# Attention with LoRA and image tokens: the batches written out, the normalisation of x in single steps, the first stage in another order

**Profiler page.** How to read it: one execution, slowest core, us unless ns; L and a number is a source line. 1 busy time by engine, 2 the same in 40 slices (tenths; PEclk the granted TensorE clock), 3 DMA queues, 4 the chain that set the end, 5 groups by cost and what they waited for, 6 DMA issues and landing times. The chain is left out here.

```text
span 1917.1 us, 33199 instructions
## 1 busy us (share of the span) xinstructions
PE 1665.3 (87%) x11205; PEld 1489.1 (78%) x11206; DVE 998.7 (52%) x2258; ACT 794.5 (41%) x1800; POOL 654.1 (34%) x689
## 2 busy tenths in 40 slices
PE   6799999999999999999999998699059899999980
PEld 4798898898898898898898998477047788888760
DVE  5567667567667667667667666554411111112115
ACT  4365565565565565565565565322111111212110
POOL 4123233223232232232232233121657626525506
PEclk9799999999999999999999999799579999999995
DMA  6910010010010010010010000583353333123119
GB/s 224 314 56 9 7 43 9 7 43 9 7 43 9 7 43 9 7 43 9 7 42 9 9 9 8 164 280 96 97 178 137 132 137 137 70 105 140 36 55 290
DMA packets 78237, 145.23 MB, mean 76 GB/s; under 512 B 8496, under 2 KB 46016, under 8 KB 78064
## 3 DMA queue, kind: packets, MB, share of 16 engines
q1 hardware_dynamic: 66576, 99.88, 16.5%
q0 software_dynamic: 10944, 43.05, 6.5%
q10 hardware_dynamic: 576, 0.40, 0.1%
HBM read 93.50 MB, written 46.14 MB: 73 GB/s over the span
## 5 line engine op out<-in xcount | busy, mean ns | idle before, releaser
L544 POOL TENSOR_TENSOR prob<-ipa_exp,rsum 112x8 f32<-112x8 f32 x128 | 25.8, 201 | 786.9 <-DVE rsum L703 786.9
L1565 PE MATMUL ps_h<-w,x_slotsT 128*128 128x512 f32 x1152 | 275.9, 398 | 11.8 <-POOL w L1466 10.2
L678 DVE TENSOR_TENSOR pT_l<-ps_ring,pT_h 125x448 fp32r<-125x448 f32 x384 | 238.1, 621 | 74.5 <-ACT pT_h L597 74.4
L1565 PEld LDWEIGHTS ps_h<-w,x_slotsT 128*128 128x128 f32 x1152 | 218.3, 192 | 57.8 <-issue 10.9
L780 PE MATMUL ps_ring<-ident,prob 112*125 112x112 f32 x1536 | 233.9, 276 | 5.9 <-POOL prob L548 4.4
L548 POOL TENSOR_SCALAR prob<-prob,rsum 112x746 f32<-112x746 f32 x256 | 226.3, 897 | 0.0
L609 ACT ACTIVATE prob<-ps_s,nmax 112x746 f32<-112x746 f32 x256 | 226.0, 885 | 0.0
L780 PEld LDWEIGHTS ps_ring<-ident,prob 112*125 112x125 f32 x1536 | 212.0, 194 | 10.9 <-issue 6.5
L597 ACT CAST pT_h<-ps_ring 125x448 fp32r<-125x448 f32 x384 | 206.2, 538 | 17.4 <-PE ps_ring L780 9.1
L789 PE MATMUL ps_ring<-pT_h,V 125*128 125x224 f32 x768 | 183.8, 284 | 8.2 <-DVE pT_l L678 2.4
L805 PE MATMUL ps_s<-K,Q 64*112 64x376 f32 x1536 | 168.7, 353 | 18.4 <-issue 12.0
(11 more groups left out here) (204 smaller groups left out, 3421.8 us busy)
## 6 DMA issues: line engine op xcount, KB each, us to landing
stage<-in_L_ffn_c_fc POOLq DMA_DIRECT2D x6, 3072.0 KB, 11.3
slots_scratch<-zero SPq DMA_DIRECT2D x1, 15104.0 KB, 46.6
stage<-in_L_ffn_c_proj POOLq DMA_DIRECT2D x6, 1536.0 KB, 7.5
x_slots<-slots_scratch SPq DMA_DIRECT2D x34, 256.0 KB, 2.7
slots_scratch<-y SPq DMA_DIRECT2D x32, 256.0 KB, 2.0
oT_scratch<-oT SPq DMA_DIRECT2D x64, 112.0 KB, 2.3
o_raw<-oT_scratch SPq DMA_DIRECT2D x8, 896.0 KB, 9.3
stage<-in_L_ffn_c_fc SPq DMA_DIRECT2D x2, 3072.0 KB, 12.2
```

What stands on the lines that cost most here:

```text
L678: last = nc.vector.tensor_tensor(pT[1][at], ps[0:KC, 0:4 * TQ].rearrange("p (c n) -> p c n", c=4), pT[0][at].bitcast(F32), ALU.subtract)
L1565: mm = nc.tensor.matmul(ps_h[:, j], xT[:, a, c], W1[buf][:, m, c, j * 512:(j + 1) * 512], start=(n == 0), stop=(n == 3 * XC - 1))
```

**Old kernel.**

| | us |
|---|---|
| median of three runs | 1915.88 |
| profiled execution | 1918.68 |
| its span in the trace | 1917.1 |
| TensorE busy (matmul) | 1665.3 (87%) |
| VectorE busy | 998.7 (52%) |
| ScalarE busy | 794.5 (41%) |
| GpSimd busy | 654.1 (34%) |
| stretch 250 to 400 us: TensorE busy | 141.42 of 150, granted clock 0.95 |
| the same stretch: VectorE busy | 100.03 of 150 |

**Reference program.**

```python
def attention_part(x, context):            # x [8, 224, 512], context [8, 750, 384]
    x = layernorm(x)
    q_in = x @ Wq + lora(x, q_down, q_up, q_alpha)
    org_ctx, ipa_ctx = context[:, :-4], context[:, -4:]
    k_in = org_ctx @ Wk + lora(org_ctx, k_down, k_up, k_alpha)
    v_in = org_ctx @ Wv + lora(org_ctx, v_down, v_up, v_alpha)
    out = attention(q_in, k_in, v_in)      # 16 heads of 64, softmax
    out = out + attention(q_in, ipa_ctx @ Wk_ipa, ipa_ctx @ Wv_ipa)
    return out @ Wo + bo + lora(out, o_down, o_up, o_alpha)
x = x + attention_part(x, ctx_768)
x = x + expert_layer(layernorm(x))         # 8 experts, 2 of them for each token
```

**Patch.** The loop over seven batches becomes plain Python, so that every batch has its own instructions and its waits have constants. The normalisation of the next x, which stood as a block at the end of slot 11 on VectorE, is given out in 17 steps, one after each late item of slots 5 to 12. The two transposes of x move from slot 14, where the first query followed with one item between, to the end of slot 13. In the first stage the image values stand one product at a time in the first q pieces, the image keys in the last q and the v pieces; GpSimd rounds two of the three up matrices; GpSimd and VectorE share the low parts of v; the first context and x are loaded from ScalarE's queue; the down matrices are turned in two parts.

```diff
+        def by_pool(i):
+            return i < first_q or (i >= first_v and i % 2 == 0)
...
             load_weights("q")
+            sp.dma_start(wvi[:], dram["Wv_ipa"].rearrange("(c p) n -> p c n", p=P)).then_inc(wvi_loaded, 16)
             sp.dma_start(wki[:], dram["Wk_ipa"].rearrange("(c p) n -> p c n", p=P)).then_inc(wki_loaded, 16)
-            sp.dma_start(wvi[:], dram["Wv_ipa"].rearrange("(c p) n -> p c n", p=P)).then_inc(wvi_loaded, 16)
             load_weights("v")
-            for h in range(2):
-                for dst, rows in ctx_rows(ctx_raw, dram["ctx"][0], h):
-                    sp.dma_start(dst, rows).then_inc(ctx_loaded[h], 16)
-            sp.dma_start(x_raw[:], dram["x_pq"][0]).then_inc(x_loaded, 16)
...
+            pool.wait_ge(up_loaded, 3 * 16)
+            for n, j in enumerate((0, 2)):
+                for r in range(2):
+                    nc.gpsimd.tensor_scalar(up3[r * RANK:(r + 1) * RANK, j], up[:, j], 1.0, 1.0, ALU.mult, ALU.mult).then_inc(up_rounded, 1)
+                    pool.wait_ge(up_rounded, 2 * n + r + 1)
 
             for i, (k, c, n, _, s, _) in enumerate(pieces):
-                if k != "q":
+                if by_pool(i):
...
-            def up_highs(j):
-                for r in range(2):
-                    last = nc.scalar.copy(up3[r * RANK:(r + 1) * RANK, j], up[:, j])
-                last.then_inc(up_high, 1)
-
             act.wait_ge(up_loaded, 3 * 16)
-            up_highs(1)
-            act.wait_ge(down_turned, 1)
-            nc.scalar.copy(downT[:], ps_down[:, 0:DC, :]).then_inc(down_copied, 1)
-            up_highs(0)
-            up_highs(2)
+            for r in range(2):
+                last = nc.scalar.copy(up3[r * RANK:(r + 1) * RANK, 1], up[:, 1])
+            last.then_inc(up_high, 1)
+            for n, part in enumerate((keys_part, other_parts)):
+                act.wait_ge(down_turned, n + 1)
+                nc.scalar.copy(downT[:, part[0]:part[-1] + 1], ps_down[:, down_place(part[0]):down_place(part[-1]) + 1, :]).then_inc(down_copied, 1)
+            for h in range(2):
...
             for i, (k, c, n, _, s, _) in enumerate(pieces):
                 act.wait_ge(eff_done, i + 1)
                 nc.scalar.activation(split[k][0][:, c, n * 512:n * 512 + 512], raw[k][:, c, n * 512:n * 512 + 512],
                                      ACT.Copy, scale=s).then_inc(high_done, 1)
-                if i == first_v + 1:
-                    act.wait_ge(kipa_done, 1)
-                    nc.scalar.copy(kipa[:, :, 0, :], ps_i[:, 0:PAIRS * B * IPA].rearrange("p (s j) -> p s j", s=PAIRS)).then_inc(kipa_h, 1)
...
+            def image_values(i):
+                n, c = i // CC, i % CC
+                if i == 0:
+                    pe.wait_ge(ictx_copied, 1)
+                    pe.wait_ge(wvi_loaded, 16)
+                mm = nc.tensor.matmul(ps_v[:, n, :], ictxT[:, c, :], wvi[:, c, n * 512:n * 512 + 512],
+                                      start=(c == 0), stop=(c == CC - 1))
+                if i == 2 * CC - 1:
                     mm.then_inc(vipa_done, 1)
 
             for i, (k, c, n, dc, _, j) in enumerate(pieces):
                 if c == 0 and n == 0:
                     pe.wait_ge(up_split, "kqv".index(k) + 1)
+                if i == first_q:
+                    pe.wait_ge(down_copied, 2)
                 if i >= 2:
                     pe.wait_ge(eff_done, i - 1)
                 nc.tensor.matmul(ps_w[:, i % 2, :], downT[:, dc, :], up3[:, j, n * 512:n * 512 + 512],
                                  start=True, stop=True).then_inc(lora_done, 1)
                 if i == first_q - 2:
                     turn_ictx()
-                if first_q <= i < first_q + PAIRS:
-                    image_keys(i - first_q)
-                if i == first_v + 1:
-                    for m in range(2):
-                        image_values(m)
+                if first_q <= i < first_q + 2 * CC:
+                    image_values(i - first_q)
+                if first_v - 2 <= i < first_v - 2 + PAIRS:
+                    image_keys(i - (first_v - 2))
...
         made.append(now(out(PAIRS - 3) + turn(u, 0) + query(PAIRS - 1) + turn(u, 1)) + then(ctx[0:2]) + now(turn(u, 2)) + then(ctx[2:4]))
         u += 1
-        made.append(then(ctx[4:6] + v0[:1]) + now(turn(u, 0)) + then(key(0, 0)) + now(turn(u, 1)) + then(key(0, 1)) + now(turn(u, 2)))
+        made.append(then(ctx[4:6] + v0[:1]) + now(turn(u, 0)) + then(key(0, 0)) + now(turn(u, 1)) + then(key(0, 1)) + now(turn(u, 2)) + then(xs))
         u += 1
-        made.append(now(out(PAIRS - 2) + turn(u, 0)) + then(xs) + now(turn(u, 1)) + then(query(0)) + now(turn(u, 2)) + then(v0[1:2]))
+        made.append(now(out(PAIRS - 2) + turn(u, 0)) + then(query(0)) + now(turn(u, 1)) + then(v0[1:2]) + now(turn(u, 2)))
...
 def inverse_roots(nc, dve, variance, root, stepped, count):
 
     x, y, t = root[:, 0], root[:, 1], root[:, 2]
+
     nc.vector.tensor_scalar(t, variance, EPS, None, ALU.add).then_inc(stepped, 1)
+    yield
     dve.wait_ge(stepped, count + 1)
     nc.vector.tensor_scalar(x.bitcast(I32), t.bitcast(I32), 1, None, ALU.logical_shift_right).then_inc(stepped, 1)
...
-    dve.wait_ge(stepped, count + 3)
+    yield
     for n in range(ROOTS):
+        dve.wait_ge(stepped, count + (3 + 3 * n))
         nc.vector.tensor_tensor(y, x, x, ALU.mult).then_inc(stepped, 1)
...
         nc.vector.scalar_tensor_tensor(out=x, in0=y, scalar=1.5, in1=x, op0=ALU.add, op1=ALU.mult).then_inc(stepped, 1)
-        dve.wait_ge(stepped, count + (6 + 3 * n))
+        yield
+    dve.wait_ge(stepped, count + (3 + 3 * ROOTS))
...
-        def each_batch(engine, first, body):
+        def each_batch(first, body):
 
             first()
-            with engine.Fori(0, B - 1) as b:
-                body(b, False)
-            body(B - 1, True)
+            for b in range(B):
+                body(b, b == B - 1)
...
                     nc.vector.bn_stats(bn[:, q], x_raw[:, q]).then_inc(x_measured, 1)
+                    yield
                 dve.wait_ge(x_measured, b * MEASURES + QT)
                 dve.sem_inc(passed, 1)
                 for q in range(QT):
                     nc.vector.bn_aggr(mv[:, q], bn[:, q]).then_inc(x_measured, 1)
+                yield
                 dve.wait_ge(x_measured, b * MEASURES + 2 * QT)
-                inverse_roots(nc, dve, mv[:, :, 1], root, x_measured, b * MEASURES + 2 * QT)
+                yield from inverse_roots(nc, dve, mv[:, :, 1], root, x_measured, b * MEASURES + 2 * QT)
                 for q in range(QT):
-                    last = nc.vector.tensor_scalar(x_raw[:, q, :], x_raw[:, q, :], mv[:, q, 0:1], root[:, 0, q:q + 1], ALU.subtract, ALU.mult)
-                last.then_inc(x_normed, 1)
+                    nc.vector.tensor_scalar(x_raw[:, q, :], x_raw[:, q, :], mv[:, q, 0:1], root[:, 0, q:q + 1], ALU.subtract, ALU.mult).then_inc(x_normed, 1)
+                    yield
...
+                normed = iter(()) if last else norm_x(b + 1)
                 for u in range(UNITS):
                     items, more, nxt = slot(b, u, last)
                     i = 2 if u % 2 == 0 else 3
@@ -717,11 +735,13 @@
                     low(items[:i])
                     if more:
                         sums_inverted(*nxt)
-                    low(items[i:])
-                    if u == 11 and not last:
-                        norm_x(b + 1)
-
-            each_batch(dve, first, body)
+                    for item in items[i:]:
+                        low([item])
+                        if 5 <= u < UNITS - 3:
+                            next(normed, None)
+                assert next(normed, "done") == "done"
...
-                            pe.wait_ge(x_normed, b + 1)
+                            pe.wait_ge(x_normed, b * QT + QT)
```

More of the change, by code:

```diff
@@ L117, in prepare @@
         up_high = sem("up_high")
+        up_rounded = sem("up_rounded")
         up_split = sem("up_split")
@@ L129, in prepare @@
         high_done = sem("high_done")
-        q_split = sem("q_split")
         low_done = sem("low_done")
@@ L139, in prepare, with down_place @@
         vipa_split = sem("vipa_split")
-        pieces = [("k", c, n, XC + c, 1.0, 1) for c in range(CC) for n in range(2)]
-        pieces += [("q", c, n, c, SCALE, 0) for c in range(XC) for n in range(2)]
+        pieces = [("k", c, n, c, 1.0, 1) for c in range(CC) for n in range(2)]
+        pieces += [("q", c, n, CC + c, SCALE, 0) for c in range(XC) for n in range(2)]
         pieces += [("v", c, n, XC + CC + c, 1.0, 2) for c in range(CC) for n in range(2)]
         first_q, first_v = 2 * CC, 2 * CC + 2 * XC
+        keys_part, other_parts = range(CC), range(CC, DC)
+        def down_place(c):
+            return c if c < CC else c + 1
+        def by_pool(i):
+            return i < first_q or (i >= first_v and i % 2 == 0)
         block = ctx.enter_context(nc.Block())
@@ L150, in load_weights @@
```

(86 more changed lines are left out.)

**Outcome.** Run time went down by 3.0%.

The changed kernel takes 1861.34 us (median of 4 runs, 1860.02 to 1862.23) against 1916.76 us for the kernel before in the same session: ratio 0.9703, interval 0.9683 to 0.9724, so 55.4 us faster. The forecast was 1841 us, 20 us too low but inside its range, near the upper end. The span in the trace goes from 1917.1 to 1859.6 us.

What follows compares the result with a forecast made beforehand. TensorE was taken to set the attention's time. Waits of 49.9 us, 20 us of lowered clock and 5 us net in the first stage made about 75 us: 1915.9 - 75 = 1841 us, range 1824 to 1864.

Steps and rivals of the forecast that it cites:

- The three waits would go: TensorE's waits at batch turns: 28.8 us before context transposes, 12.0 issue before scores, 9.1 before first query; sum 49.9 us.
- The single steps find room beside the drains: Attention: x normalisation in single steps between drains finds room on VectorE, busy for only two thirds of a batch.
- small new waits: Small new waits of VectorE would eat into the gain of about 75 us; no size given.
- The clock gives back 20 us over all batches: TensorE's granted clock after gaps at batch turns: seven times 2.0 and six times 1.0 us give 20 us more.
- the long wait: TensorE's wait before the context transposes, 28.8 us in seven pieces, while VectorE normalises x at the end of slot 11.
- the jump: The loop's jump back between batches: six issue gaps before the scores, 12.0 us, none once written out.
- the wait before the first query: At the batch turn TensorE waits for the x drain directly ahead of query 0: 9.1 us in seven pieces.
- Attention in sum: TensorE in the attention: 49.9 us of waits gone, plus 20 us more from the clock.
- The first stage would start the attention 5 us sooner: First stage: image values go forward into the q pieces, image-key products stand among the last v pieces; 5 us net.
- Longer straight code would not stall the engines: Attention: instruction stalls of 10 us or more per batch, ending near 1925 us, given little chance; slower overall 0.03.
- Two premises: Straight attention program about eight times as long; instructions executed nearly the same.

**Why the prediction was right in its direction and 20 us too low.**

The main cause of the gain: at the turn from batch to batch TensorE no longer waits for the long block on VectorE, for the jump of the loop and for the drain of x, and without those gaps its clock falls once over six batches where it fell twelve times. Over these six batches TensorE is idle for 30.4 us less (52.3 to 21.9) and needs 25.5 us less for the same matmuls (805.0 to 779.5), 55.9 us together; a batch takes 133.6 us and not 142.9.

- **The three waits would go, 49.9 us.** Right: none is left at the seven turns. Each is tied to its part by undoing it alone. With the block put back the kernel took 1882.9 us and a wait of 4.0 us per batch stood there again; with the loop put back 1885.2 us and six gaps of 12.2 us in all; with the transposes of x put back 1886.0 us and 7.7 us of waits over six batches.
- **The single steps find room beside the drains.** This step failed: VectorE had room on average, two thirds busy, but a step just ahead of the last drain of a slot (the copy of turned probabilities out of PSUM) delays the output product that needs it. That cost TensorE 18.2 us of waits over six batches, 23.1 over the attention; the prediction named small new waits and put nothing in the sum for them. With the block back it was 3.1 us over six batches. The steps were not the same work as the block either: one that takes 0.16 us in the block took 1.48 us as a single step, and ended when an operation of GpSimd beside it ended. It stands ahead of a wait of 1.68 us in each batch, the largest piece of the 18.2; that GpSimd holds it up is read from the times and was not tried.
- **The clock gives back 20 us over all batches.** Too small: 25.5 us over six batches alone. The sum had priced two stretches of one turn, 2.0 us behind the long wait and 1.0 us behind the jump, and nothing behind the wait before the first query. In the kernel before the lowered clock went on behind the two that were priced (0.88 from 907 to 911 us and from 944 to 950 us), and it fell behind the wait before the first query too, in three of six turns (0.55 from 208 to 210 us).
- **Attention in sum.** 70 us were forecast, 66.4 came (1.1 + 55.9 + 9.4 over three stretches of the trace, the last of which holds the later stages too), but through two errors against each other: new waits left out, clock priced too low.
- **The first stage would start the attention 5 us sooner.** Wrong, and the largest part of the miss: it starts 8.9 us later, 60.3 us after 51.4. The step had weighed the order of the image products and passed over the loads moved to ScalarE's queue. ScalarE is held for 18.8 us while it issues seven loads, and every weight piece needs its high part from it. With only the loads put back on SyncE's queue the attention starts at 45.1 us, 6.3 sooner than in the kernel before, and the kernel takes 1848.4 us against 1861.3. So the stage without the moved loads came out near the forecast (6.3 us against 5), and the loads were the step left out; which of the other parts brings the 6.3 us is not shown. The Trainium skill's page "Perfetto Trace Analysis", section "DMA Instruction — HWDGE (DVE, Sync)", says that the issuing sequencer is free for its next instruction only once the descriptors are generated; this trace agrees, with 16.53 us for six loads and 3.10 us for the seventh.
- **Longer straight code would not stall the engines.** Right: no issue gap is left in TensorE's waits in the six batches, and the jump was the stall, about 2.0 us each time. Two premises were off without harm: the code of the batches grew from two copies (one in the loop, one behind it) to eight, four times and not eight, and the executed instructions were not nearly the same but fell from 33,199 to 29,535. The Trainium skill's page "Runtime: NRT & Kernel Launch", section "Instruction fetch mechanics", says that a taken branch breaks the sequential prefetch of instructions; the trace agrees so far, as its gaps stood only where the loop jumps back and returned with it. Whether fetching fills the gap, no run here shows.

The three parts do not simply add. Undone one at a time they lengthened the six batches by 16.9, 25.5 and 21.8 us, 64.2 in all, where the whole change had brought 55.9. The first of the three is net of the 15.1 us of waits that the steps had added and the block takes away.

**What to carry to other kernels.**

A load issued from ScalarE's queue held that engine for the issue, here up to 8.4 us for one load; put loads where nobody waits behind them, and count a moved load as work of its new engine. A gap of TensorE can cost more than its length: put back one at a time over six batches, the block with its waits of 23.8 us, the loop with 12.2 and the transposes of x with 7.7 cost 7.7, 13.1 and 12.9 us of TensorE's busy time besides. When a block is spread into steps, look for the drain that TensorE waits for next and keep the steps away from it, and look at what GpSimd runs beside each step; the average share of the engine shows neither.

**What the runs showed of the hardware that was not expected.**

- The clock's answer to a gap is not a function of the gap's length alone. A wait of 1.68 us before the same output product left the granted clock at 1.00 in five of six batches of the changed kernel, and was followed by 0.50, the lower of its two levels, in five of six where only the transposes of x stood elsewhere. A move that removed 7.7 us of waits over six batches was thus worth 21.8 us.
- A small step of VectorE can take nine times as long beside GpSimd: 1.48 us where the same step takes 0.16 us in the block. Between 413 and 433 us of the changed kernel each of the seven steps on two columns that began while GpSimd worked ended within 0.05 us of the end of an operation of GpSimd, and the four others took 0.14 or 0.15 us.
- Issuing loads took about as long on ScalarE's queue as on SyncE's: 16.53 and 18.46 us for the six loads of the context, 3.10 and 2.79 us for x. The single issues differ widely: on ScalarE's queue those of the context took from 0.26 to 8.43 us:

```profile
L211 ACTq DMA_DIRECT2D ctx_raw<-in_ctx x6: 262/636/8429, 14.1 to 22.2; - x6
```

The columns are shortest, median and longest in ns, and the first and last start in us.
